# Attention and feed-forward blocks on eight cores: the second batch's state combination, update and unit 1's key masks on GpSimd between the halves, VectorE's maxima in one run

## Chip, cores and metric

One Trainium2 chip, the same program on 8 cores, each with 2 of the 16 sequences. The metric is the time of one execution on the device in microseconds, which is that of the slowest core. Cores don't exchange data.

## What is computed

Each sequence has 256 tokens of width 128, and goes through four steps:

```python
x = x + attention_a(layernorm(x))      # causal, 16 heads of 8, no bias
x = x + ffn(layernorm(x))
x = x + attention_b(layernorm(x))      # not causal, gamma, beta, biases, maximum subtracted
x = x + ffn(layernorm(x))
# ffn: gf = sigmoid(net(mean over tokens)), then three cycles of
    tf = sigmoid(w4 . gelu(w3 . gelu(w2 . gelu(w1 . out))))          # one number per token
    coupling = 0.1 + range * (0.7 * gf + 0.3 * tf - 0.5) * 2
    out = out + coupling * twist(out)                                # twist(twist(x)) = -x
```

## The kernel before, in words

A core's two sequences are called batches 0 and 1 (`NB` = 2); X holds them as four tiles of 128 tokens by 128. The program has two halves (p = 0, 1), each an attention over both batches and a feed-forward. In an attention the 16 heads go in groups of 4, so there are 4 units to a batch (g = 0 to 3) and 8 to a half. The text counts the units of the second half from 0; in the code they belong to B = NB (batch 0) and B = NB + 1 (batch 1).

Work on one unit: TensorE makes queries and keys from the normalised input (`make_qk`); ScalarE and VectorE bring them from PSUM as a high part and a low part (`high_parts`, `low_parts`); keys are copied once per head with the other heads' rows cleared (`mask_k_dve` or `mask_k_pool` for three heads, `mask_k_act` for the fourth; tile `km`). TensorE then computes scores for the maxima in four pieces (`scores_for_max`, line 361), VectorE takes their maxima (`maxima`, line 569) and spreads them over `mw` (`spread_maxima`), TensorE transposes `mw` (`turn_max`, line 374), ScalarE puts the result in as a row of the queries (`max_row`). Only then are the scores proper computed (`scores`, line 393), the exponentials taken on ScalarE, and multiplied with V (`times_v`). Three PSUM banks hold the score pieces, so a piece waits until the maximum before the last two is taken.

The feed-forward's first two cycles are not carried out on the state one by one: alpha = 1 - c0 c1 and beta = c0 + c1 (`two_cycles`) combine x and its twist (`combine`: `base` and `tw`), and the third cycle is X = base + c2 tw (`update`). Between the halves, the second batch's feed-forward of the first half still runs while the first batch's attention of the second half starts; then batch 1's input is normalised (`next_norm`, `ln.moments`, `ln.root` on GpSimd, `norm_before`), transposed (`turn_x(B + 1)`, `copy_xh`, `low_x`), and needed in `make_qk` of unit 4.

The order on each engine is written out by hand: each engine has one queue, runs its instructions in that order, and waits on semaphores. TensorE has additional multiplications of zeros (`busy`, line 222) that only keep it active. The lines that matter: VectorE's list between the halves (1443 to 1479), GpSimd's list (1529 to 1538), TensorE's `first_unit` and `second_unit` (1059 to 1093), ScalarE's `first_unit` (1252 to 1260).

Of the kernel before, what the change touches and what calls it, by code (L numbers as in the profile page):

```python
# [81 lines left out]
def allocate(nc, ctx):  # L82
    def sb(name, shape, dt=F32):
        return ctx.enter_context(nc.sbuf_tensor(name, shape, dt))

    S = {"ctx": ctx}
    for name, layout in (("const", CONST), ("wa", WEIGHTS_A), ("wb", WEIGHTS_B), ("wf", WEIGHTS_F)):
        S[name + "_in"] = sb(name + "_in", [P, width(layout)])
        S[name] = views(S[name + "_in"], layout)
    for name, shape, dt in (  # L90
            ("X", [P, NT, D], F32), ("N", [P, NT, D], F32), ("ident_h", [P, P], BF16), ("causal_h", [P, HG, P], BF16), ("zeros_h", [P, 2 * T], BF16),
            ("max_row", [P, HG], F32), ("minus_half", [P, 2], F32), ("ar3", [P, 1], F32), ("ar7", [P, 1], F32), ("cb4", [P, 1], F32), ("gb3", [P, 1], F32),
            ("tiny", [P, 1], F32),
            ("wqkha", [P, 2, G, SL], F32R), ("wqkla", [P, 2, G, SL], F32R),
            ("wqkhb", [P, 2, G, SL], F32R), ("wqklb", [P, 2, G, SL], F32R),

            ("stats", [P, LNS, 2, 6], F32), ("mv", [P, LNS, 2, 2], F32), ("veps", [P, LNS, 2], F32), ("rstd", [P, LNS, 2], F32),

            ("km", [P, G, HG, T], F32R), ("vx", [P, NB, 2, 2 * HG * VB], F32), ("mw", [P, 2, 2, P - SL], F32),
            ("xn", [P, NB, 2, D], F32), ("xnT", [P, NB, T], F32), ("xh", [P, NB, T], F32R), ("xl", [P, NB, T], F32R),  # L100
            ("qk", [P, G, 2, T], F32R), ("rmax", [P, 2, 2, HG], F32), ("probs", [P, 2, HG, 2 * T], F32),
            ("os", [P, 2 * T], F32), ("rec", [P, 4 * 2 * HG], F32), ("y", [P, 2, D], F32), ("yT", [P, T], F32),

            ("nT", [P, NB, T], F32), ("tN", [P, NT, D], F32), ("sums", [P, NB], F32),
            ("gh1", [D // 2, NB], F32), ("gh2", [D // 4, NB], F32), ("gate", [P, NB], F32), ("off", [P, NB], F32),
            ("h1", [P, NB, T], F32), ("h2", [P, NB, HT], F32), ("h3", [64, NB, HT], F32),
            ("w0", [P, NB, 2, D], F32), ("w1_stream", [P, NB, 2, D], F32), ("u_stream", [P, NB, 2, 2, D], F32),
            ("tht", [P, NB, CYCLES, 2], F32), ("ct", [P, NB, CYCLES, 2], F32), ("minus_c", [P, NB, 2], F32),
            ("alpha", [P, NB, 2], F32), ("beta", [P, NB, 2], F32), ("minus_beta", [P, NB, 2], F32),
            ("base", [P, NT, D], F32), ("tw", [P, NT, D], F32)):  # L110
        S[name] = sb(name, shape, dt)
    S["ps"] = ctx.enter_context(nc.psum_tensor("ps", [P, 8, 2 * T], F32))

    def sem(name):
        S[name] = ctx.enter_context(nc.semaphore(name))

    for name in (

            "const_in_sem", "wa_in_sem", "wb_in_sem", "wf_in_sem", "x0_in_sem", "x1_in_sem", "stored",

                        "busy_ready", "zeroed", "max_rowed", "km_rows", "high_a", "low_a", "high_b", "low_b", "consts_h", "f_ready", "wv_ones",

            "ln_sums", "ln_moments", "vepsr", "rsq",

            "lnr", "xt", "xhr", "xlr", "xtr",

            "vg", "vxr", "osb", "ot", "yn", "yt", "ytc", "pj", "res", "normed", "biased",

            "gen", "hi", "lo", "kmr", "kmr2",

            "mr", "mt", "mrow", "kept", "kept2", "pv",

            "mx", "red", "st", "ex", "rec_step"):
        sem(name)
    return S
# [534 lines left out]
def feed_forward_steps(nc, S, p):  # L670
# [31 lines left out]
    ur, updated, twisted, offr, dstep = (by_batch(n) for n in ("u_ready", "updated", "twisted", "off_ready", "dve_step"))  # L702
    counts = S.setdefault("dve_step_counts", [0] * NB)
    rows = [slice(2 * b, 2 * b + 2) for b in range(NB)]

# [127 lines left out]
    def done(instruction, b):  # L835
        counts[b] += 1
        instruction.then_inc(dstep[b], 1)
# [36 lines left out]
    def token_coupling(b, k):  # L874
        dve = nc.vector
        after(dve, tta, b, k + 1, 3)
        done(dve.tensor_scalar(ct[:, b, k, :], tht[:, b, k, :], S["ar3"][:], off[:, b:b + 1], ALU.mult, ALU.add), b)

    def two_cycles(b):

# [39 lines left out]
    def twist(b):  # L920
# [5 lines left out]
            last = pool.tensor_scalar(dst[:, :, to * q:(to + 1) * q], src[:, :, from_ * q:(from_ + 1) * q], sign, None, ALU.mult)  # L926
        last.then_inc(twisted[b], 1)

    step.twist = twist
    step.updated = lambda eng, b: after(eng, updated, b, 1, 1)  # L930
    return step
# [13 lines left out]
def before_norm(p, b):  # L945

    return 2 * NB * p + b
# [6 lines left out]
def run(nc, S, block, pre, ln, att, ffs, out):  # L954
# [27 lines left out]
    def _(pe):  # L982
# [76 lines left out]
        def first_unit(B):  # L1059

            att.scores(B, 0, 0)
            att.make_qk(B, 2)
            att.scores(B, 0, 1)
            att.scores_for_max(B, 1, 0)
            att.scores_for_max(B, 1, 1)
            att.scores(B, 0, 2)
            att.turn_x(B + 1)
            busy(6, 2)
            att.scores_for_max(B, 1, 2)
            att.scores(B, 0, 3)  # L1070
            busy(6, 3)
            att.scores_for_max(B, 1, 3)
            att.make_qk(B, 3)
            att.turn_max(B, 1)
            att.scores_for_max(B, 2, 0)
            att.scores_for_max(B, 2, 1)
            busy(6, 2)
# [125 lines left out]
    def _(act):  # L1203
# [48 lines left out]
        def first_unit(B):  # L1252
            att.exponentials(B, 0, 0)
            high_parts(B, 2)
            for i in range(1, HG):
                att.exponentials(B, 0, i)
            att.copy_xh(B + 1)
            att.mask_k_act(B, 2)
            high_parts(B, 3)
            att.max_row(B, 1)  # L1260

        def feed_forward(p):
            ff = ffs[p]
# [66 lines left out]
    def _(dve):  # L1330
        def norm_before(p, b):
            ln.scaled(before_norm(p, b), b, S["xn"][:, b]).then_inc(S["lnr"], 1)
# [87 lines left out]
        def next_norm(p, b):  # L1420
            ffs[p].updated(dve, b)
            ln.sums(before_norm(p + 1, b), b)
# [29 lines left out]
        att.low_parts(NB, 0, banks[0], (1,))  # L1452
        att.mask_k_dve(NB, 0)
        att.low_parts(NB, 0, banks[0], (0,))
        ffs[0].two_cycles(1)
        att.maxima(NB, 0, 0)
        ffs[0].combine(1, 0)
        att.maxima(NB, 0, 1)
        att.maxima(NB, 0, 2)
        ffs[0].combine(1, 1)  # L1460
        att.maxima(NB, 0, 3)
        att.spread_maxima(NB, 0)
        att.low_parts(NB, 1, banks[1])
        ffs[0].token_coupling(1, 2)
        ffs[0].update(1)
        next_norm(0, 1)
        ln.moments(before_norm(1, 1), twice=True)
        att.mask_k_dve(NB, 1)
        att.copy_v_dve(NB)
        norm_before(1, 1)  # L1470
        att.maxima(NB, 1, 0)
        att.low_parts(NB, 2)
        att.maxima(NB, 1, 1)
        att.maxima(NB, 1, 2)
        att.low_x(NB + 1)
        att.maxima(NB, 1, 3)
        att.spread_maxima(NB, 1)
        att.low_parts(NB, 3)
        maxima(NB, 2)
        for u in range(1, UNITS):  # L1480
            unit(1, u)
        feed_forward(1)
# [13 lines left out]
    @block.gpsimd  # L1496
    def _(pool):
        def unit(p, u):
            (B, g), n2, back = (ahead(p, u, n) for n in (0, 2, -1))
            b, inside, before = B % NB, made_inside(p, u), made_at_end(p, u - 1)  # L1500
            if u == 0:
                att.mask_k_pool(*n2)
            if u == 2:
                att.mask_k_pool(*before)
            if p == 0 and back:
                att.keep_causal_pool(*back, 1)
            if u == 2:
                att.mask_k_pool(*inside)
            elif before:
                att.mask_k_pool(*before)  # L1510
            if p == 0:
                att.keep_causal_pool(B, g, 0)
            if u == 0:
                att.mask_k_pool(*inside)
            if b == 1 and g == 2:
                ln.root(after_norm(p, 0))
            if b == 1 and g == 3:
                ffs[p].twist(0)
            if p and u in (4, 5):
                att.add_bias(NB * p + u - 4)  # L1520
            if p == 0 and b == 0 and g == 2:
                pre.feed_forward_weights()

        pre.clear()
        ln.root(before_norm(0, 0))
        pre.low_parts(pool, "a", (1,))
        ln.root(before_norm(0, 1))
        att.mask_k_pool(0, 1)
        for u in range(UNITS):
            unit(0, u)  # L1530
        pre.low_parts(pool, "b", (0,))
        pre.low_parts(pool, "b", (1,))
        ln.root(after_norm(0, 1))
        ffs[0].twist(1)
        ln.root(before_norm(1, 0))
        ln.root(before_norm(1, 1))
        for u in range(UNITS):
            unit(1, u)
        ln.root(after_norm(1, 1))
        ffs[1].twist(1)  # L1540
# [74 lines left out]
```

## Time and profile before

| | us |
|---|---|
| median of 3 runs (161.8 to 162.1) | 162.05 |
| the profiled execution | 162.6 |
| its span on the slowest core, core 0 | 160.8 |
| spans of all cores | 156.5 to 160.8 |
| busy: TensorE, VectorE, ScalarE, GpSimd | 141.4, 111.0, 92.6, 47.7 |

Busy TensorE is not TensorE at its peak: the zero multiplications (33.0 us) are in it. The part that the change touches is between the halves, some 80 to 103 us after the start of the span. Times in the rows below are microseconds from that start, except where a number is called ns. The granted clock is the share of TensorE's full clock.

### The profile page before, as it was taken

To read this page: it belongs to the slowest core of one execution; us is meant where nothing else is said; L and a number is where in the kernel's file an instruction comes from. 1 tells how busy PE (TensorE), PEld (TensorE's weight loads), DVE (VectorE), ACT (ScalarE), POOL (GpSimd) and SP (SyncE) were. 2 spreads that over 40 slices of the span, in tenths; PEclk is the share of its full clock that TensorE was granted. 3 is DMA by queue.
4 is the path that set the end of the run, shared out by engine and by line. 5 is a ranking of instruction groups with operands and counts; after the bars stand their busy time and mean duration, and the time that the engine had idled before them with its cause. 6 is when DMAs were issued, how large, how long until landed. Compare 5 with 4: busy or idle time off the path is not lost.

```text
span 160.8 us, 2770 instructions; the slowest of 8 cores (156.5 to 160.8 us)
## 1 busy us (share of the span) xinstructions
PE 141.4 (88%) x959; PEld 89.4 (56%) x959; DVE 111.0 (69%) x310; ACT 92.6 (58%) x221; POOL 47.7 (30%) x89
## 2 busy tenths in 40 slices
PE   6579997999999878899994986999999899889980
PEld 2156675677656555365552764877766546446320
DVE  5675969558775436687689998587996704766682
ACT  8215296768875753451574572787886784445230
POOL 7411046476634770501000133033360130040000
PEclk9999999999999999999999598799999999999999
DMA  5720000000000000000000000000000000000101
GB/s 89 219 83 0 0 0 0 4 2 8 0 0 0 0 4 0 0 4 0 0 0 2 0 0 4 0 0 0 0 6 0 0 4 0 2 0 0 37 0 33
DMA packets 1678, 2.01 MB, mean 13 GB/s; under 512 B 128, under 2 KB 1280, under 8 KB 1664
## 3 DMA queue, kind: packets, MB, share of 16 engines
q1 hardware_dynamic: 1664, 1.83, 4.4%
q8 instruction: 8, 0.13, 0.3%
q14 instruction: 6, 0.05, 0.1%
HBM read 1.57 MB, written 0.26 MB: 11 GB/s over the span
## 4 chain that ended last, share of the span: by engine, by line
PE 62%; DVE 19%; ACT 9%; issue 4%; DMA 3%; POOL 1%; SPq 1%; DVEq 0%
PE ps L222 8%; PE ps L412 7%; PE ps L361 7%; PE ps L393 6%; DVE rmax L569 5%; PE ps L374 4%; DMA const_in<-const 3%; ACT probs L494 3%; PE ps L735 2%; PE ps L779 2%; PE ps L390 2%; PE ps L765 2%; PE ps L330 2%; PE ps L331 2%; PE ps L334 2%
## 5 line engine op out<-in xcount | busy, mean ns | idle before, releaser
L494 ACT ACTIVATE probs<-ps 128x384 f32<-128x384 f32 (+1 forms) x64 | 33.4, 542 | 16.0 <-PE ps L393 8.0
L569 DVE TENSOR_REDUCE rmax<-ps 128x2 f32<-128x512 f32 (+1 forms) x56 | 36.6, 686 | 8.5 <-PE ps L365 4.7
L222 PE MATMUL ps<-zeros_h 128*128 128x512 bf16 x103 | 33.0, 428 | 1.4 <-POOL zeros_h L155 1.4
L646 POOL TENSOR_TENSOR km<-qk,const_in 96x512 fp32r<-96x512 f32 (+1 forms) x13 | 16.0, 1234 | 35.5 <-DVE qk L550 18.5
L361 PE MATMUL ps<-km,qk 96*128 96x512 f32 x56 | 23.4, 470 | 0.6 <-ACT km L478 0.3
L256 POOL TENSOR_TENSOR rstd<-veps,minus_half 128x2 f32<-128x2 f32 x8 | 5.7, 717 | 49.5 <-DVE veps L251 49.4
L412 PE MATMUL ps<-probs,vx 128*32 128x256 f32 (+1 forms) x256 | 17.8, 358 | 1.0 <-DVE probs L585 1.0
L393 PE MATMUL ps<-qk,km 128*128 128x256 f32 x64 | 14.9, 334 | 0.7 <-ACT probs L494 0.7
L393 PEld LDWEIGHTS ps<-qk,km 128*128 128x128 f32 x64 | 11.6, 214 | 5.9 <-issue 2.3
L222 PEld LDWEIGHTS ps<-zeros_h 128*128 128x128 bf16 x103 | 9.2, 108 | 9.6 <-issue 5.0
L374 PE MATMUL ps<-const_in,mw 128*32 128x128 f32 x64 | 10.0, 279 | 4.1 <-DVE mw L577 4.0
L655 POOL TENSOR_SCALAR_AFFINE_SELECT probs<-probs 128x256 f32<-128x256 f32 x30 | 11.4, 406 | 6.5 <-ACT probs L494 6.4
L361 PEld LDWEIGHTS ps<-km,qk 96*128 96x128 f32 x56 | 10.5, 201 | 3.4 <-issue 2.1
L813 ACT ACTIVATE h<-ps,wf_in 128x256 f32<-128x256 f32 x12 | 5.5, 473 | 11.9 <-PE ps L742 9.1
L478 ACT ACTIVATE km<-qk,const_in 96x256 fp32r<-96x256 f32 x24 | 11.3, 502 | 0.8 <-DVE qk L548 0.6
L412 PEld LDWEIGHTS ps<-probs,vx 128*32 128x32 f32 x256 | 8.5, 109 | 5.7 <-issue 1.6
L389 PE MATMUL ps<-qk,km 128*128 128x128 f32 x32 | 9.7, 302 | 1.5 <-ACT probs L494 1.5
L548 DVE TENSOR_TENSOR qk<-ps,qk 32x256 fp32r<-32x256 f32 x16 | 6.7, 420 | 4.8 <-ACT qk L464 2.6
L390 PE MATMUL ps<-qk,km 128*128 128x256 f32 x32 | 10.0, 333 | 0.0
L485 ACT ACTIVATE qk<-ps 32x256 fp32r<-32x256 f32 x16 | 6.0, 377 | 6.7 <-PE ps L374 6.2
L374 PEld LDWEIGHTS ps<-const_in,mw 128*32 128x32 f32 x64 | 5.7, 109 | 6.8 <-DVE mw L577 5.0
L550 DVE SCALAR_TENSOR_TENSOR qk<-ps,wb_in,qk 32x256 fp32r<-32x256 f32 x16 | 7.7, 479 | 2.4 <-ACT qk L466 1.9
(132 smaller groups left out, 260.2 us busy)
## 6 DMA issues: line engine op xcount, KB each, us to landing
wf_in<-weights_f SPq DMA_DIRECT2D x1, 436.0 KB, 6.6
wb_in<-weights_b SPq DMA_DIRECT2D x1, 389.0 KB, 7.0
X<-x_in SPq DMA_DIRECT2D x2, 128.0 KB, 3.9
wa_in<-weights_a SPq DMA_DIRECT2D x1, 256.0 KB, 4.7
y_out<-X SPq DMA_DIRECT2D x2, 128.0 KB, 1.9
const_in<-const SPq DMA_DIRECT2D x1, 194.5 KB, 5.2
```

Of the source, the lines that this page charges most:

```text
L222: nc.tensor.matmul(S["ps"][0:rows, bank, :], S["zeros_h"][:, 0:rows], S["zeros_h"][:], start=True, stop=True)
L361: last = pe.matmul(m, qk[0:SL, g, 0, t * P:(t + 1) * P], km[0:SL, g, heads, 0:keys], start=True, stop=True)
L374: last = pe.matmul(TR[SL:P, t * P:(t + 1) * P], mw[:, u % 2, t, :], ident, start=True, stop=True)
L389: pe.matmul(s[:, T:3 * P], km[:, g, i, P:T], q[:, P:T], start=True, stop=True)
L390: last = pe.matmul(s[:, 0:T], km[:, g, i, 0:P], q, start=False, stop=True, skip_group_check=True)
L393: last = pe.matmul(s[:, c * T:(c + 1) * T], km[:, g, i, c * P:(c + 1) * P], q, start=True, stop=True)
L412: last = pe.matmul(O[32 * i:32 * i + 32, n * T + skip:(n + 1) * T], vx[:, b, c, col:col + 32], probs[:, u % 2, i, c * T:(c + 1) * T - skip ...
L478: last = act.activation(km[0:SL, g, i, :], qk[0:SL, g, 1, :].bitcast(F32), ACT.Copy, scale=S["const"]["head_rows"][0:SL, i:i + 1])
L494: act.activation(probs[:, u % 2, i, 0:cols], ST[i % 2][:, 0:cols], ACT.Exp, scale=scale).then_inc(S["ex"], 1)
L569: dve.reduce_max(rmax[:, u % 2, t, heads], MX[n % 3][:, 0:cols].rearrange("p (i k) -> p i k", k=keys), AX).then_inc(S["red"], 1)
L646: pool.tensor_tensor(km[0:SL, g, 0:n, :], qk[0:SL, g, 1, :].bitcast(F32).unsqueeze(1).broadcast_to([SL, n, T]), S["const"]["head_rows"][0: ...
L655: last = pool.affine_select(out=w, in_=w, compare_op=ALU.is_ge, fill=0.0, base=0, pattern=[[0, 2], [1, P]], channel_multiplier=-1)
```

## The change

Four edits, all between the halves:

- two_cycles, combine, the third coupling and the update of batch 1 leave VectorE and are carried out on GpSimd, in its own order: two_cycles_pool in 10 instructions (three tiny ones on 128x2, seven on 128x256, both token tiles at once), update_pool in three. GpSimd waits on a semaphore (`pool_step`) for its own results. two_cycles_pool comes after the root of batch 0's norm, then unit 1's key masks, then update_pool, then the root of batch 1's norm; unit 2's and unit 3's key masks follow as before.
- Unit 1's key masks go from VectorE (three instructions) to GpSimd (one).
- VectorE takes the four maxima of unit 0 one after the other. The copy of V moves up; batch 1's statistics move between unit 1's third and fourth maxima, its normalising behind unit 1's spread, low_x between unit 2's second and third maxima.
- turn_x of batch 1 moves behind turn_max of unit 1 on TensorE, and copy_xh behind max_row of unit 1 on ScalarE.

The core of the diff (a semaphore name and the list of steps left out):

```diff
@@ -702,6 +704,7 @@
     ur, updated, twisted, offr, dstep = (by_batch(n) for n in ("u_ready", "updated", "twisted", "off_ready", "dve_step"))
     counts = S.setdefault("dve_step_counts", [0] * NB)
     rows = [slice(2 * b, 2 * b + 2) for b in range(NB)]
+    coupled = {}
@@ -875,6 +878,7 @@
         dve = nc.vector
         after(dve, tta, b, k + 1, 3)
         done(dve.tensor_scalar(ct[:, b, k, :], tht[:, b, k, :], S["ar3"][:], off[:, b:b + 1], ALU.mult, ALU.add), b)
+        coupled[b, k] = counts[b]
     def two_cycles(b):
@@ -926,6 +930,48 @@
             last = pool.tensor_scalar(dst[:, :, to * q:(to + 1) * q], src[:, :, from_ * q:(from_ + 1) * q], sign, None, ALU.mult)
         last.then_inc(twisted[b], 1)
+    def each(per_token):
+        return per_token.unsqueeze(2).broadcast_to([P, 2, D])
+
+    def pool_done(instruction):
+        S["pool_steps"] = S.get("pool_steps", 0) + 1
+        instruction.then_inc(S["pool_step"], 1)
+
+    def pool_all_done():
+        nc.gpsimd.wait_ge(S["pool_step"], S["pool_steps"])
+
+    def two_cycles_pool(b):
+
+        q = nc.gpsimd
+        c0, c1 = ct[:, b, 0, :], ct[:, b, 1, :]
+        n, tn, t, s = N[:, rows[b], :], tN[:, rows[b], :], tw[:, rows[b], :], base[:, rows[b], :]
+        q.wait_ge(dstep[b], coupled[b, 1])
+        q.tensor_tensor(beta[:, b, :], c0, c1, ALU.add)
+        pool_done(q.tensor_tensor(alpha[:, b, :], c0, c1, ALU.mult))
+        pool_all_done()
+        pool_done(q.tensor_scalar(alpha[:, b, :], alpha[:, b, :], -1.0, 1.0, ALU.mult, ALU.add))
+        pool_all_done()
+        q.tensor_tensor(t, tn, each(alpha[:, b, :]), ALU.mult)
+        q.tensor_tensor(s, n, each(alpha[:, b, :]), ALU.mult)
+        pool_done(q.tensor_tensor(n, n, each(beta[:, b, :]), ALU.mult))
+        pool_all_done()
+        q.tensor_tensor(t, t, n, ALU.subtract)
+        q.tensor_tensor(s, s, X[:, rows[b], :], ALU.add)
+        pool_done(q.tensor_tensor(tn, tn, each(beta[:, b, :]), ALU.mult))
+        pool_all_done()
+        pool_done(q.tensor_tensor(s, s, tn, ALU.add))
+
+    def update_pool(b):
+        q = nc.gpsimd
+        c, t = ct[:, b, 2, :], tw[:, rows[b], :]
+        after(q, tta, b, 3, 3)
+        pool_done(q.tensor_scalar(c, tht[:, b, 2, :], S["ar3"][:], off[:, b:b + 1], ALU.mult, ALU.add))
+        pool_all_done()
+        pool_done(q.tensor_tensor(t, t, each(c), ALU.mult))
+        pool_all_done()
+        q.tensor_tensor(X[:, rows[b], :], t, base[:, rows[b], :], ALU.add).then_inc(updated[b], 1)
+
+    step.two_cycles_pool, step.update_pool = two_cycles_pool, update_pool
     step.twist = twist
     step.updated = lambda eng, b: after(eng, updated, b, 1, 1)
     return step
@@ -1064,7 +1110,6 @@
             att.scores_for_max(B, 1, 0)
             att.scores_for_max(B, 1, 1)
             att.scores(B, 0, 2)
-            att.turn_x(B + 1)
             busy(6, 2)
             att.scores_for_max(B, 1, 2)
             att.scores(B, 0, 3)
@@ -1072,6 +1117,7 @@
             att.scores_for_max(B, 1, 3)
             att.make_qk(B, 3)
             att.turn_max(B, 1)
+            att.turn_x(B + 1)
             att.scores_for_max(B, 2, 0)
             att.scores_for_max(B, 2, 1)
             busy(6, 2)
@@ -1254,10 +1300,10 @@
             high_parts(B, 2)
             for i in range(1, HG):
                 att.exponentials(B, 0, i)
-            att.copy_xh(B + 1)
             att.mask_k_act(B, 2)
             high_parts(B, 3)
             att.max_row(B, 1)
+            att.copy_xh(B + 1)
         def feed_forward(p):
             ff = ffs[p]
@@ -1452,31 +1498,25 @@
         att.low_parts(NB, 0, banks[0], (1,))
         att.mask_k_dve(NB, 0)
         att.low_parts(NB, 0, banks[0], (0,))
-        ffs[0].two_cycles(1)
-        att.maxima(NB, 0, 0)
-        ffs[0].combine(1, 0)
-        att.maxima(NB, 0, 1)
-        att.maxima(NB, 0, 2)
-        ffs[0].combine(1, 1)
-        att.maxima(NB, 0, 3)
-        att.spread_maxima(NB, 0)
+        maxima(NB, 0)
         att.low_parts(NB, 1, banks[1])
-        ffs[0].token_coupling(1, 2)
-        ffs[0].update(1)
-        next_norm(0, 1)
-        ln.moments(before_norm(1, 1), twice=True)
-        att.mask_k_dve(NB, 1)
         att.copy_v_dve(NB)
-        norm_before(1, 1)
         att.maxima(NB, 1, 0)
         att.low_parts(NB, 2)
         att.maxima(NB, 1, 1)
         att.maxima(NB, 1, 2)
-        att.low_x(NB + 1)
+        next_norm(0, 1)
+        ln.moments(before_norm(1, 1), twice=True)
         att.maxima(NB, 1, 3)
         att.spread_maxima(NB, 1)
+        norm_before(1, 1)
         att.low_parts(NB, 3)
-        maxima(NB, 2)
+        att.maxima(NB, 2, 0)
+        att.maxima(NB, 2, 1)
+        att.low_x(NB + 1)
+        att.maxima(NB, 2, 2)
+        att.maxima(NB, 2, 3)
+        att.spread_maxima(NB, 2)
         for u in range(1, UNITS):
             unit(1, u)
         feed_forward(1)
@@ -1533,6 +1573,9 @@
         ln.root(after_norm(0, 1))
         ffs[0].twist(1)
         ln.root(before_norm(1, 0))
+        ffs[0].two_cycles_pool(1)
+        att.mask_k_pool(NB, 1)
+        ffs[0].update_pool(1)
         ln.root(before_norm(1, 1))
         for u in range(UNITS):
             unit(1, u)
```

## Rows read from the trace of the kernel before

**Rows 1.** the view of the cores: span and mean granted clock of each core.

```profile
core 0: 160.8 us, clock 0.978
...
core 2: 156.5 us, clock 0.998
```

**Rows 2.** the chain that ended last, core 0: start us, us, what.

```profile
83.97 0.34 DVE base L897
```

**Rows 3.** VectorE in order of time, core 0: start, us, line, operation, [idle before].

```profile
80.03 0.61 DVE L860 SCALAR_TENSOR_TENSOR u_stream<-w_stream,ct,u_stream 128x128 f32<-128x128 f32 x2
...
83.36 0.69 DVE L569 TENSOR_REDUCE rmax<-ps 128x2 f32<-128x512 f32 x1
...
83.97 0.34 DVE L897 SCALAR_TENSOR_TENSOR base<-N,alpha,X 128x128 f32<-128x128 f32 x1
...
85.08 1.28 DVE L569 TENSOR_REDUCE rmax<-ps 128x2 f32<-128x512 f32 x2
...
88.31 0.99 DVE L550 SCALAR_TENSOR_TENSOR qk<-ps,wb_in,qk 32x256 fp32r<-32x256 f32 x2
...
90.31 0.48 DVE L238 BATCH_NORM_STATS2 stats<-X 128x6 f32<-128x128 f32 x2
...
91.19 0.87 DVE L558 TENSOR_SCALAR km<-qk,const_in 96x256 fp32r<-96x256 f32 x3
...
92.08 0.49 DVE L595 TENSOR_TENSOR vx<-ps,wb_in 128x128 f32<-128x128 f32 x2
...
92.49 0.60 DVE L262 TENSOR_SCALAR xn<-X,mv,rstd 128x128 f32<-128x128 f32 x2
...
96.06 0.54 DVE L536 TENSOR_SCALAR xnT<-ps,wb_in 128x256 f32<-128x256 f32 x1
...
96.98 0.68 DVE L569 TENSOR_REDUCE rmax<-ps 128x2 f32<-128x512 f32 x1
```

**Rows 4.** TensorE in order of time, core 0.

```profile
82.83 0.49 PE L361 MATMUL ps<-km,qk 96*128 96x512 f32 x1 [0.15 <-DVE qk L550]
...
88.34 0.62 PE L374 MATMUL ps<-const_in,mw 128*32 128x128 f32 x4 [2.15 <-DVE mw L577]
...
98.48 0.73 PE L361 MATMUL ps<-km,qk 96*128 96x512 f32 x2
...
103.50 0.30 PE L374 MATMUL ps<-const_in,mw 128*32 128x128 f32 x1
```

**Rows 5.** TensorE in order of time, core 2.

```profile
85.38 0.62 PE L374 MATMUL ps<-const_in,mw 128*32 128x128 f32 x4 [2.15 <-DVE mw L577]
...
87.53 0.40 PE L393 MATMUL ps<-qk,km 128*128 128x256 f32 x2
...
95.54 0.73 PE L361 MATMUL ps<-km,qk 96*128 96x512 f32 x2
...
99.28 0.30 PE L374 MATMUL ps<-const_in,mw 128*32 128x128 f32 x1
```

**Rows 6.** stretches, core 0: busy by engine, PEclk the granted clock.

```profile
99.00:102.60 3.60, 3.60 (x14) 3.01 (x14) 2.62 (x5) 1.99 (x4) 0.92 (x1) 0.54 0.02 5
```

**Rows 7.** groups by line and form on GpSimd, core 0: busy us, mean ns.

```profile
L646 POOL TENSOR_TENSOR km<-qk,const_in 96x768 fp32r<-96x768 f32 x6 | 8.8, 1464 | 18.5 <-DVE qk L550 18.5
...
L664 POOL TENSOR_TENSOR X<-X,wb_in 128x256 f32<-128x256 f32 x2 | 1.4, 730 | 0.0
```

**Rows 8.** GpSimd in order of time, core 0.

```profile
1.62 0.19 POOL L159 TENSOR_SCALAR_AFFINE_SELECT max_row<-max_row 128x4 f32<-128x4 f32 x1 [0.24 <-POOL max_row L157]
...
55.30 1.92 POOL L926 TENSOR_SCALAR tN<-N 128x64 f32<-128x64 f32 x4
...
66.70 1.36 POOL L926 TENSOR_SCALAR tN<-N 128x64 f32<-128x64 f32 x4 [0.72 <-DVE N L262]
...
91.36 0.73 POOL L256 TENSOR_TENSOR rstd<-veps,minus_half 128x2 f32<-128x2 f32 x1 [15.19 <-DVE veps L251]
```

**Rows 9.** VectorE in order of time, core 0, earlier stretch.

```profile
55.97 0.69 DVE L585 TENSOR_TENSOR probs<-probs,const_in 128x512 f32<-128x512 f32 x1 [1.61 <-ACT probs L494]
```

More of the change, by code:

```diff
@@ L131, in allocate @@
             "mr", "mt", "mrow", "kept", "kept2", "pv",
+            "pool_step",
             "mx", "red", "st", "ex", "rec_step"):
```

## Prediction

> **What bounds the kernel now.** I read the views in this order. First the cores [rows 1]: core 0 is the slowest, 160.8 us, and core 2, whose TensorE clock was hardly held back (0.998), needed 156.5 us. Then the chain that ended last [rows 2]: between the two halves of the kernel it runs through VectorE, and VectorE's combining of the second batch's state (base, tw) stands in it. Then VectorE's instructions in order of time [rows 3]: from the first maximum at 83.36 us they follow one another with hardly a gap until the third unit's scores are asked for. TensorE waits behind them: its transpose of the first unit's maxima starts at 88.34 after 2.15 us of idling for `mw` [rows 4], and a second pause like it ends shortly before 98.48. So in this stretch of some 15 us VectorE's length sets the time. TensorE pays a second time: from 99.0 to 102.6 core 0 was granted 0.54 of its clock, the lower level of 1.2 GHz, right after TensorE had paused [rows 6]. From the first scores of unit 2 to the transpose of that unit's maxima core 0 took 98.48 to 103.50, 5.02 us [rows 4]; core 2, at full clock, 95.54 to 99.28, 3.74 us [rows 5]. GpSimd, between 76.2 and 94 us, does one short root [rows 8].
>
> **The change part by part.** Units of the second half are counted from 0.
>
> *First maxima.* VectorE loses the two halves of combine. One lasts from 83.97 to 85.08, 1.11 us [rows 3], and the other has the same four instructions: 2.2 us out of the path to the first transpose. The small instructions of two_cycles lay in VectorE's wait for the first scores (scores start 82.83 [rows 4], maximum 83.36 [rows 3]), so dropping them gives nothing. The later scores of this unit come a little behind, and I give back 0.15. The transpose moves from 88.34 to about 86.3.
>
> *Coupling, update, key masks.* VectorE also loses the third coupling with the update (from the end of the low parts, 88.31 + 0.99, to 90.31: 1.0 us) and unit 1's key masks (91.19 to 92.08: 0.9 us) [rows 3]. Normalising (0.60) and low_x (96.06 to 96.98: 0.92) move behind the second transpose [rows 3].
>
> *GpSimd's new work.* It may start once the second coupling of batch 1 is done, at 80.0 (next_u follows it at 80.03 [rows 3]). two_cycles_pool is three small instructions, four waits for its own results and seven instructions over 128x256. No row of the kernel before has exactly these. The nearest large one is the bias addition, 0.73 us, 128x256 with two inputs [rows 7]; from below, the key masks, 1.46 us for 768 columns, also with a spread operand, give 0.49 for 256 columns [rows 7]. The nearest small one is 0.19 us after an own wait of 0.24; from above the root, 0.73 [rows 8]. Taken: 7 x 0.73 + 3 x 0.19 + 4 x 0.24 = 6.6 us, the bias addition being the same shape. Ends: 7 x 0.49 + 0.6 = 4.0 us with free waits; 7 x 0.73 + 3 x 0.73 + 4 x 0.24 = 8.3 us, and 0.6 more for a collision, 8.9 us. So the chain ends at 86.7, between 84.0 and 88.9.
>
> A collision is seen once: the four tN instructions took 1.92 us at 55.30 but 1.36 at 66.70 [rows 8], and at 55.97 VectorE ran a 0.69 us instruction with two inputs in SBUF [rows 9]. That is 0.56 us of GpSimd's time, and VectorE has such an instruction, next_u, at the start of the new chain. The Trainium skill's SBUF — State Buffer, "Who interferes with whom", states that a VectorE instruction with two SBUF inputs and a GpSimd instruction that reads SBUF lock each other out, the second to issue waiting in full; the trace agrees with its 0.56 us. By that rule VectorE's reductions out of PSUM are free beside GpSimd, and the sum gets at most the length of next_u.
>
> *Key masks of unit 1.* They wait on GpSimd's queue behind that chain, and for the low part of the keys, which VectorE now finishes at about 86.3 + 0.5 = 86.75. With 1.46 us they are ready at 88.25. TensorE wants them when it has done what stands between: on core 2 from the transpose at 85.38 to the scores at 87.53 plus 0.24 for those [rows 5], so 2.4 us after 86.3, at 88.7. In the forecast they are hidden with 0.4 us to spare; at the upper end (chain until 88.9, masks until 90.4) they come 1.7 us late, at the lower end they gain nothing. VectorE has done low parts and V's copy (0.99 + 0.49) by 87.75 and now waits: from scores to maximum is 0.53 (82.83 to 83.36), so it goes on at 89.2.
>
> *To the second transpose.* One maximum 0.69, low parts 0.99, two maxima 1.28, statistics to veps 0.88 (90.31 to 91.19), one maximum 0.69 [rows 3], plus some 0.3 for small gaps and the spread: 94.05. The statistics wait for GpSimd's update, which is queued behind the masks: one small instruction, two large ones, two own waits, 2.1 us, done near 90.4; VectorE asks at 92.2, so this wait has 1.8 us to spare.
>
> *The new wait.* GpSimd's root stands ahead of unit 2's key masks in its queue, and its veps is there only at 93.1. Before, those masks needed no such delay. Root 0.73 [rows 8] and masks 1.46 [rows 7] end at 95.4, and the scores of unit 2 start at 95.45 against 98.48: the gain so far is **3.0 us**, although the transpose itself gains more. The moved turn_x, copy_xh and xn lie in this wait: no cost.
>
> *To the third transpose.* VectorE: maxima from 95.98, two 1.28, low_x 0.92, two 1.28, spread: 99.75, which would be 3.75 us earlier than 103.50. TensorE: at full clock 95.45 + 3.74 = 99.2, behind VectorE; with core 0's low clock 95.45 + 5.02 = 100.5, 3.0 us earlier. The new pause of TensorE, from about 92 to 95.4 with only the transposes in it, is at least as long as the one after which the clock fell, so I take the low clock. After this point the order of instructions is as before, nothing waits for anything outside, and the shift reaches the end.
>
> **Forecast.** The profiled execution took 162.6 us (span 160.8 and 1.8 around it), 0.55 above the median of the runs, 162.05. Minus 3.05 it is 159.55, span 157.75; on the median **159.0 us**. All cores show the same VectorE stretch, so the slowest of them should move like core 0.
>
> **Rivals.**
> 1. *The clock does not fall again.* The first pause of 2.15 us [rows 4] all but goes, the second comes some 4 us earlier, and a clock that fell in it could be back when unit 2's scores start; then VectorE sets the third transpose: 3.75 us gained, 158.3. Against it: the long pause that is left. Chance 0.18.
> 2. *GpSimd comes late for unit 1's masks.* Collisions and small instructions at the price of a root: 1.7 us late, everything after it late by that, 160.7. For it: one queue, and only 0.4 us to spare. Between this and the forecast lies every price between; chance 0.20.
> 3. *Slower: GpSimd's large instructions cost twice the bias addition* (1.46 each, two of them also in the update). The chain then ends at 91.8, the masks at 93.3, 4.6 us after TensorE wants them: 1.6 us lost on balance, 163.6. It loses from the point where the chain ends after some 90.2 (86.7 + 0.4 to spare + 3.05), which is 1.23 us per large instruction. Against it: the masks, with a spread operand as well, run at 1.46 for three times the columns. Chance 0.09.
> 4. *It moves nothing*: the third transpose is held by something else that stays at its old place, as copy_xh and low_x now stand later; the gain ends within 0.3 us of zero, 162.0. Against it: low_x ends at about 98.2, ahead of the maxima that are awaited there. Chance 0.05.
>
> **How the numbers follow.** Forecast 0.48 (158.6 to 159.6), rivals as above. From 157.9, a little better than rival 1, to 160.9, which takes in rival 2, the range leaves out rivals 3 and 4 and some edge, under 0.2. Faster by over 0.2% (0.3 us, about what a measurement of this kernel can tell from no change): 0.48 + 0.18 + 0.20 = 0.86; the same 0.05; slower 0.09.
>
> **What would show it.** In the profile after: maxima of the first unit in one run and the first transpose near 86.3 without 2 us of waiting; GpSimd's chain from 80.0 to about 86.7, with 0.7 us for each large instruction; unit 1's scores asked for at 88.7 and not kept by `km` from GpSimd; the second transpose near 94, then TensorE waiting for unit 2's masks until 95.4, released by GpSimd and not VectorE; the granted clock in the 4 us behind that. I am wrong if GpSimd's instructions over 128x256 take over 1 us, if TensorE waits over a microsecond for unit 1's masks, or if the stretch shrinks and the time doesn't.

## Result: slower, and the profile after

The changed kernel takes 164.41 us (163.57 to 164.63), against 162.07 for the kernel before on the same chip: a ratio of 1.0133, 95% interval 1.0106 to 1.0159. The forecast was 159.0, in a range of 157.9 to 160.9. The profiled execution took 164.63 us; its span is 162.9 us, on core 1.

The cores, span and mean granted clock, of the kernel after:

```profile
core 1: 162.9 us, clock 0.948
...
core 3: 158.4 us, clock 0.977
```

Four cores (1, 2, 4 and 7) stand at 162.2 to 162.9 us with a mean clock of 0.947 or 0.948; core 3, with 0.977, at 158.4. In this execution the span goes with the clock that TensorE was granted. The rows that follow are of core 1. VectorE in order of time, for [rows 3]:

```profile
79.97 0.48 DVE L552 SCALAR_TENSOR_TENSOR qk<-ps,wb_in,qk 32x256 fp32r<-32x256 f32 x1 [0.21 <-ACT qk L468]
80.48 2.19 DVE L560 TENSOR_SCALAR km<-qk,const_in 96x256 fp32r<-96x256 f32 x3
...
83.77 2.08 DVE L571 TENSOR_REDUCE rmax<-ps 128x2 f32<-128x512 f32 x3 [0.59 <-PE ps L363]
...
92.20 0.69 DVE L571 TENSOR_REDUCE rmax<-ps 128x2 f32<-128x512 f32 x1 [3.73 <-PE ps L363]
...
95.27 0.49 DVE L240 BATCH_NORM_STATS2 stats<-X 128x6 f32<-128x128 f32 x2
...
97.06 1.73 DVE L264 TENSOR_SCALAR xn<-X,mv,rstd 128x128 f32<-128x128 f32 x2
```

The first row is unit 0's first low part, which was at 80.88 on core 0 before; times counted from it can be compared. The second row is the key to the result: the three key masks of unit 0 take 2.19 us. The same three instructions took 0.87 for unit 1 in [rows 3], and 0.87 or 0.88 for unit 0 on every core before. The three maxima in one run behind them keep 0.69 us each. Far down, the normalising of batch 1, 0.60 in [rows 3], takes 1.73. GpSimd at the same time, for [rows 8]:

```profile
79.16 0.20 POOL L949 TENSOR_TENSOR beta<-ct 128x2 f32<-128x2 f32 x1 [3.90 <-DVE ct L880]
...
79.91 0.61 POOL L954 TENSOR_TENSOR tw<-tN,alpha 128x256 f32<-128x256 f32 x1
...
82.47 0.77 POOL L959 TENSOR_TENSOR base<-base,X 128x256 f32<-128x256 f32 x1
...
83.89 0.73 POOL L962 TENSOR_TENSOR base<-base,tN 128x256 f32<-128x256 f32 x1
87.52 1.46 POOL L648 TENSOR_TENSOR km<-qk,const_in 96x768 fp32r<-96x768 f32 x1 [2.90 <-DVE qk L552]
...
90.08 0.73 POOL L972 TENSOR_TENSOR X<-tw,base 128x256 f32<-128x256 f32 x1
...
96.99 1.46 POOL L648 TENSOR_TENSOR km<-qk,const_in 96x768 fp32r<-96x768 f32 x1
```

The chain (two_cycles_pool, ten instructions) runs from 79.16 to 84.62, 5.5 us, with hardly a gap. VectorE's masks lie wholly beside it, and the normalising at 97.06 lies beside unit 2's masks at 96.99. TensorE, for [rows 4]:

```profile
83.23 0.50 PE L363 MATMUL ps<-km,qk 96*128 96x512 f32 x1 [1.46 <-DVE qk L552]
...
86.64 1.49 PE L224 MATMUL ps<-zeros_h 128*128 128x512 bf16 x3
88.05 1.06 PE L376 MATMUL ps<-const_in,mw 128*32 128x128 f32 x4
...
91.77 0.63 PE L363 MATMUL ps<-km,qk 96*128 96x512 f32 x2
...
97.10 0.62 PE L376 MATMUL ps<-const_in,mw 128*32 128x128 f32 x4 [1.90 <-DVE mw L579]
98.84 0.69 PE L308 MATMUL ps<-const_in,xn 128*128 128x128 f32 x2 [1.12 <-DVE xn L264]
99.18 1.20 PE L363 MATMUL ps<-km,qk 96*128 96x512 f32 x2
...
105.32 0.30 PE L376 MATMUL ps<-const_in,mw 128*32 128x128 f32 x1
```

TensorE, which before waited 0.15 us for the first scores, now idles for 1.46. Behind that its granted clock falls. The stretches, busy time by engine, then the granted clock (PEclk) as the third number from the end, for [rows 6]:

```profile
85.00:91.60 6.60, 6.60 (x25) 4.44 (x25) 3.15 (x8) 3.23 (x6) 3.13 (x4) 0.51 0.00 1
97.00:105.20 8.20, 6.98 (x27) 5.47 (x27) 7.05 (x13) 3.01 (x6) 2.91 (x3) 0.58 0.01 2
```

From 85.0 to 91.6 it is 0.51, the lower level of 1.2 GHz. VectorE's maxima are spread at 86.92, but TensorE's queue still has V's product and three zero multiplications (1.49 us, 0.81 at full clock) ahead of the transpose, which starts at 88.05, 8.1 us after the first low part: later than before (7.5), though VectorE has 2.2 us less to do. Everything up to unit 1's first scores (91.77) runs at the low clock. GpSimd had the masks for them ready at 88.98. At 98.84 TensorE idles 1.12 us more for `xn`, and the second stretch of low clock carries the third transpose to 105.32.

The kernel before had a low stretch in the first place too, but behind its first transpose; core 0 before:

```profile
88.00:91.60 3.60, 3.26 (x16) 2.64 (x16) 3.33 (x14) 1.51 (x4) 0.24 (x1) 0.64 0.00 0
```

And the clock doesn't fall on every core. Core 3 of the kernel after, in the same execution, has masks of 2.19 us and the same pause:

```profile
82.73 0.49 PE L363 MATMUL ps<-km,qk 96*128 96x512 f32 x1 [1.47 <-DVE qk L552]
...
86.20 0.62 PE L376 MATMUL ps<-const_in,mw 128*32 128x128 f32 x4
```

```profile
85.00:91.60 6.60, 6.48 (x40) 4.40 (x40) 5.03 (x12) 5.64 (x11) 3.13 (x4) 1.00 0.01 1
```

It was granted 1.00 there, and its first two transposes come 6.7 and 14.5 us after its first low part (79.46), where core 1's come 8.1 and 17.1. Its third comes after 21.4 us, against 25.4 on core 1 and 22.6 on core 0 before. So most of what the change lost against the kernel before goes with a clock that falls early; e4 below tests it.

### The profile page after: what moved, and what is told of

Same layout as the page of the kernel before. It is cut to its first block, busy times and chain, and to the rows that moved or that the text cites. A ratio compares the mean times of both kernels' runs of the same rounds, so it can differ in the third digit from the quotient of the medians.

```text
span 162.9 us, 2764 instructions; the slowest of 8 cores (158.4 to 162.9 us)
## 1 busy us (share of the span) xinstructions
PE 143.4 (88%) x959; PEld 90.2 (55%) x959; DVE 109.4 (67%) x292; ACT 92.5 (57%) x221; POOL 55.9 (34%) x103
## 4 chain that ended last, share of the span: by engine, by line
PE 65%; DVE 16%; ACT 8%; issue 4%; DMA 3%; POOL 1%; SPq 1%; DVEq 0%
PE ps L363 8%; PE ps L224 8%; PE ps L414 7%; PE ps L395 6%; PE ps L376 4%; DVE rmax L571 4%; DMA const_in<-const 3%; ACT probs L496 2%; PE ps L738 2%; PE ps L782 2%; PE ps L336 2%; PE ps L332 2%; PE ps L392 2%; PE ps L768 2%; PE ps L333 2%
## 5 line engine op out<-in xcount | busy, mean ns | idle before, releaser
L648 POOL TENSOR_TENSOR km<-qk,const_in 96x512 fp32r<-96x512 f32 (+1 forms) x14 | 17.5, 1249 | 34.9 <-DVE qk L552 18.4
L363 PE MATMUL ps<-km,qk 96*128 96x512 f32 x56 | 24.0, 481 | 1.7 <-DVE qk L552 1.5
L480 ACT ACTIVATE km<-qk,const_in 96x256 fp32r<-96x256 f32 x24 | 11.3, 502 | 0.8 <-DVE qk L550 0.6
L880 DVE TENSOR_SCALAR ct<-tht,ar,off 128x2 f32<-128x2 f32 x11 | 3.3, 296 | 8.2 <-ACT tht L831 8.1
```

The costliest lines, as they stand in the source:

```text
L363: last = pe.matmul(m, qk[0:SL, g, 0, t * P:(t + 1) * P], km[0:SL, g, heads, 0:keys], start=True, stop=True)
L480: last = act.activation(km[0:SL, g, i, :], qk[0:SL, g, 1, :].bitcast(F32), ACT.Copy, scale=S["const"]["head_rows"][0:SL, i:i + 1])
L648: pool.tensor_tensor(km[0:SL, g, 0:n, :], qk[0:SL, g, 1, :].bitcast(F32).unsqueeze(1).broadcast_to([SL, n, T]), S["const"]["head_rows"][0: ...
```

## Experiments

Theory A: VectorE's instructions with one source, from SBUF to SBUF (key masks, normalising), and GpSimd's instructions lock each other out, and the pause that this makes for TensorE costs clock on top. Theory B: GpSimd's single queue brings its results too late. Theory C: only the clock. Each ran beside the kernel before on the same chip, the experiments on three different ones; ratios are to that. (The semaphore `kmr` counts the units whose first three key masks are done; UNITS + 1 stands for unit 0.)

| run | us | ratio (95%) |
|---|---|---|
| the change | 164.41 | 1.0133 (1.0106 to 1.0159) |
| e1: chain behind unit 0's masks | 161.30 | 0.9945 (0.9925 to 0.9965) |
| e2: unit 2's masks ahead of the root | 162.41 | 1.0030 (1.0010 to 1.0049) |
| e3: both | 159.93 | 0.9865 (0.9838 to 0.9892) |
| e4: zeros in the pause | 162.71 | 1.0033 (1.0015 to 1.0051) |
| d1: before, GpSimd additions beside the masks | 163.95 | 1.0099 (1.0065 to 1.0133) |
| d2: before, GpSimd memsets beside the masks | 164.17 | 1.0117 (1.0077 to 1.0157) |
| f1: unit 0's masks on ScalarE | 164.52 | 1.0168 (1.0109 to 1.0227) |
| g1: state stays on VectorE | 163.28 | 1.0077 (1.0053 to 1.0101) |
| f3: e3 and zeros | 159.74 | 0.9857 (0.9827 to 0.9887) |
| e5: e3, small instructions first | 158.51 | 0.9789 (0.9767 to 0.9812) |

### e1: GpSimd's chain behind VectorE's masks of unit 0

```diff
         q.wait_ge(dstep[b], coupled[b, 1])
+        q.wait_ge(S["kmr"], UNITS + 1)
```

> The changed kernel with one wait more: GpSimd's chain for the state starts only when VectorE has finished unit 0's key masks. Theory A (the two engines lock each other out: VectorE's one-source instructions inside SBUF, the key masks and the normalising, stand still while GpSimd works, and the pause this makes for TensorE then also costs clock): the three masks take 0.87 us again instead of 2.19, TensorE's pause of 1.46 us before the first scores goes, unit 1's masks come about 0.8 us later than TensorE wants them, the normalising still takes 1.7 us; about 161.5 us, between 160.8 and 162.5. Theory B (the time is lost in GpSimd's one queue: state, then unit 1's masks, then root, then unit 2's masks, each late for TensorE): everything on that queue starts 2.3 us later, so 165 to 166 us.

One wait *more* makes the kernel 3.1 us faster. VectorE in order of time in e1:

```profile
80.64 0.88 DVE L560 TENSOR_SCALAR km<-qk,const_in 96x256 fp32r<-96x256 f32 x3
...
93.89 1.73 DVE L264 TENSOR_SCALAR xn<-X,mv,rstd 128x128 f32<-128x128 f32 x2
```

The masks are back at 0.88 and the normalising still takes 1.73, and the time is 161.30, with 161.5 expected: as theory A had it. Theory B, by which a later chain can only hurt, falls as the main cause.

### e2 and e3: unit 2's masks ahead of the root

```diff
         ffs[0].update_pool(1)
+        att.mask_k_pool(NB, 2)
         ln.root(before_norm(1, 1))
```

(and not again at the start of `unit(1, 0)`); e3 has the line of e1 too.

> The changed kernel with unit 2's key masks ahead of batch 1's root in GpSimd's queue. Theory A: the normalising takes 0.60 us again instead of 1.73, unit 0's masks still 2.19; unit 2's scores some 1.2 us earlier; about 163.2 us. Theory B: the wait behind the root was the greatest late thing in the queue; over 2 us are gained, 162.2 us or less.

> Both edits: the chain starts behind VectorE's masks of unit 0, and unit 2's key masks stand ahead of the root. Theory A: masks 0.87 and normalising 0.60, both collisions gone, and what was forecast for the change comes back: 159.8 us, between 159.0 and 160.8, faster than before. Theory B: GpSimd's chain starts 2.3 us later and only the wait behind the root is saved: 163 to 164 us.

In e2 the normalising takes 0.60 and unit 0's masks 2.19. It gained 2.0 us, more than theory A's 1.2, less than theory B's figure: the edit takes away the collision and also the wait behind the root, and its time can't part the two. The rows bound the first: in the changed kernel unit 2's masks on GpSimd are done at 98.45 (96.99 + 1.46) and its scores start at 99.18, behind `xn`, so without the collision they could have started at most 0.7 us earlier. The rest of the gain is the order of GpSimd's queue, or the clock. So theory B's wait is real here; but the forecast had it in its sum, and it isn't what the forecast missed. In e3 both collisions are gone; VectorE and TensorE in order of time in e3, core 2:

```profile
81.55 0.88 DVE L560 TENSOR_SCALAR km<-qk,const_in 96x256 fp32r<-96x256 f32 x3
...
94.80 0.60 DVE L264 TENSOR_SCALAR xn<-X,mv,rstd 128x128 f32<-128x128 f32 x2
```

```profile
86.61 0.62 PE L376 MATMUL ps<-const_in,mw 128*32 128x128 f32 x4 [0.25 <-DVE mw L579]
...
89.43 0.71 PE L363 MATMUL ps<-km,qk 96*128 96x512 f32 x2 [0.28 <-issue]
...
94.85 0.62 PE L376 MATMUL ps<-const_in,mw 128*32 128x128 f32 x4 [1.96 <-DVE mw L579]
...
95.65 0.71 PE L363 MATMUL ps<-km,qk 96*128 96x512 f32 x2
```

Masks 0.88, normalising 0.60, and the time is 159.93, with 159.8 expected: 4.5 us less than the change, 2.1 less than before. TensorE idles 0.28 ahead of unit 1's first scores at 89.43; GpSimd's masks for them end at 89.33.

### e4: zeros in TensorE's pause

```diff
         ffs[0].layer2(1, 2)
-        busy(2, 1)
+        busy(2, 7)
         att.scores_for_max(NB, 0, 0)
```

> The changed kernel with seven zero multiplications instead of one ahead of the first scores, which fill TensorE's pause of 1.46 us there and nothing else. Theory A: masks still 2.19 us and normalising 1.73; the clock stays up behind the pause, so the first transpose follows the spread at once (6.7 us after unit 0's first low part instead of 8.1), and about half of the loss against the forecast returns: 161.5 to 162.5 us. Theory C (the low clock is the whole cause, VectorE's longer instructions would have been hidden): nearly all returns, 160 us or less. Theory B: nothing, 164 us or more.

TensorE in order of time and one stretch of e4, core 3:

```profile
83.20 1.69 PE L224 MATMUL ps<-zeros_h 128*128 128x512 bf16 x7
...
88.54 0.62 PE L376 MATMUL ps<-const_in,mw 128*32 128x128 f32 x4
```

```profile
85.00:91.60 6.60, 6.43 (x35) 4.23 (x35) 4.45 (x11) 4.32 (x9) 3.77 (x6) 1.00 0.01 1
```

The masks still take 2.19 us, yet the clock stays at 1.00 from 85.0 to 91.6, and the first transpose comes 6.8 us after the first low part (81.78) instead of 8.1. 1.7 of the lost microseconds return: 162.71 is just above theory A's 161.5 to 162.5 and far from theory C's 160. So the collision costs directly and through the clock: of the 3.1 us that e1 gives back, e4 gives back 1.7 with the masks as long as before, which leaves 1.4 beside the 1.32 by which they are longer.

### d1 and d2: the collision by itself, in the kernel before

```diff
         ln.root(before_norm(1, 0))
+        pool.wait_ge(S["lo"], 2 * G * NB + 1)
+        for i in range(4):
+            pool.tensor_tensor(S["scratch"][:, 4 + 2 * i:6 + 2 * i, :], S["scratch"][:, 0:2, :], S["scratch"][:, 2:4, :], ALU.add)
         ln.root(before_norm(1, 1))
```

d2 has two memsets of 1536 columns in their place. No other work reads the scratch tile or waits for it. Both runs also have one memset of the scratch tile at the kernel's start (0.5 us). On the profiled cores it delays nothing up to this stage by more than the cores differ: the first low part is at 81.12 in d1 and 79.97 in d2, against 80.88 before, and the first transpose follows after 9.0 and 10.2 us, against 7.5.

> The kernel before, and nothing of the change: only four GpSimd additions over 128x256 on a scratch tile that nobody uses, started together with VectorE's three key masks of unit 0. Theory A (lock between the two engines): the masks take 2.0 to 2.2 us instead of 0.87, the first scores come 1.2 us later, TensorE pauses ahead of them, and the time is 163.2 to 164.5 us, though GpSimd keeps nobody waiting by a semaphore. Theory B (GpSimd's queue): masks 0.87 us, 162.1 us.

> The kernel before with two GpSimd memsets of 1536 columns (1.4 us each) on a scratch tile in the same place, which only write. If the lock covers GpSimd's writes too, the masks take 1.4 us more, 2.3 us or so, and the time goes to 163.2 us or more; if it is only for GpSimd's reads, masks 0.87 us and 162.1 us.

VectorE and GpSimd in d1 (core 4), then in d2 (core 0):

```profile
81.64 2.39 DVE L559 TENSOR_SCALAR km<-qk,const_in 96x256 fp32r<-96x256 f32 x3
```

```profile
81.68 2.92 POOL L1539 TENSOR_TENSOR scratch<-scratch 128x256 f32<-128x256 f32 x4 [5.27 <-DVE qk L551]
```

```profile
80.49 3.26 DVE L559 TENSOR_SCALAR km<-qk,const_in 96x256 fp32r<-96x256 f32 x3
```

```profile
80.51 2.84 POOL L1539 MEMSET scratch<- 128x1536 f32 x2 [5.24 <-DVE qk L551]
```

Four GpSimd instructions that touch nothing of the kernel's make the masks 2.39 us long, more than the 2.0 to 2.2 expected, and the kernel before 1% slower. Two memsets, which read nothing, make it 3.26, more than I expected: the masks end 0.4 us after the second memset (83.75 against 83.35). Theory A stands, for GpSimd instructions that read and write and for those that only write. In time d2 can't be told from d1, though its masks are 0.9 us longer; why isn't tested.

### f1: the masks on ScalarE

```diff
-        att.mask_k_dve(NB, 0)                 # VectorE's list
-        att.mask_k_act(NB, 0)                 # ScalarE's list
+        att.mask_k_act(NB, 0, all_heads=True)
```

> The changed kernel with all four key masks of unit 0 on ScalarE, beside the same GpSimd chain. Theory A, for these two engines alone: ScalarE's masks keep their 0.50 us each (some 0.41 apart), the first scores start some 2.6 us after unit 0's first low part (3.3 in the changed kernel, 1.95 before), the normalising still takes 1.73 us, 161.3 to 162.3 us. If GpSimd holds up every engine that reads and writes SBUF beside it, ScalarE's masks grow past 0.6 us each and the time stays at 164 us.

ScalarE and TensorE in f1, core 3, in the profiled execution, which took 166.23 us against 164.41 to 164.54 in the other three and had mean granted clocks of 0.84 to 0.94:

```profile
82.04 1.69 ACT L482 ACTIVATE km<-qk,const_in 96x256 fp32r<-96x256 f32 x4
```

```profile
84.76 0.61 PE L776 MATMUL ps<-h,wf_in 128*64 128x128 f32 x2 [0.86 <-ACT h L823]
```

ScalarE's four masks run 0.42 us apart beside GpSimd's chain: ScalarE isn't held. But the time missed what I expected. The next gelu is queued behind the masks, and TensorE idles 0.86 us for it at 84.76. That a new pause took the old one's place, with a loss of clock on five cores (0.50 to 0.72 from 85.0 to 91.6), is what the rows of this one execution suggest; no run tests it.

### g1: the state stays on VectorE

The change without `two_cycles_pool` and `update_pool`: combine, coupling and update between VectorE's maxima as before.

> The changed kernel without the move of the state: two_cycles, combine, coupling and update stay on VectorE where they were, unit 1's masks on GpSimd and the new order stay. Theory A: unit 0's masks 0.87 us, VectorE has 3.2 us more than with the chain on GpSimd, normalising still 1.73 us; 162 to 163.3 us, so 1 to 2 us worse than the chain started behind the masks (161.3), and better than the change as it is. Theory B (the queue): GpSimd's queue is nearly empty, 161 us or less.

Masks 0.88, normalising 1.73, 163.28 us. Against e1, which has the same collision in the normalising, moving the state to GpSimd is worth 2.0 us. But g1 has a collision that e1 hasn't. Its third coupling, a tiny instruction of 0.29 us, meets GpSimd's masks of unit 1 (87.78 to 89.24):

```profile
88.25 1.02 DVE L880 TENSOR_SCALAR ct<-tht,ar,off 128x2 f32<-128x2 f32 x1
```

So up to 0.7 of the 2.0 us may be this wait. The order and unit 1's masks alone, with these two collisions, are slower than before.

### f3 and e5: what is left

f3 puts `busy(6, 9)` into TensorE's last long pause of e3. In e5 the wait of e1 stands ahead of the seven large instructions, behind the three small ones.

> Both orders (159.9 us) with nine zero multiplications ahead of the second transpose, in TensorE's last long pause (1.96 us of idling there). If the clock is still worth something once the collisions are gone, the stretch behind it runs at full clock and 0.4 us or more are gained, 159.5 us or less; if VectorE alone sets the third transpose there (it was asked for 0.45 us after the spread on the slowest core), 159.6 to 160.0 us.

> Both orders, but GpSimd's three small instructions run ahead of VectorE's masks of unit 0, and only the seven large ones wait for the masks. Theory A: nothing of unit 0's masks is lost (0.87 us), GpSimd's chain ends 0.7 us earlier, unit 1's first scores, which waited some 0.4 us for GpSimd, start 0.4 us earlier: 159.5 us. If unit 1's scores were not really kept by GpSimd: 159.9 us.

f3 can't be told from e3, though on its profiled core the third transpose follows the second after 5.4 us, against 5.8 in e3; it then waits 0.70 us for VectorE. e5 beats both kernels: 158.51 us, 2.1% under before, more than the 159.5 expected. TensorE in e5, core 1:

```profile
86.25 0.62 PE L376 MATMUL ps<-const_in,mw 128*32 128x128 f32 x4
...
88.64 0.63 PE L363 MATMUL ps<-km,qk 96*128 96x512 f32 x2
...
93.97 0.62 PE L376 MATMUL ps<-const_in,mw 128*32 128x128 f32 x4 [1.92 <-DVE mw L579]
...
94.78 0.72 PE L363 MATMUL ps<-km,qk 96*128 96x512 f32 x2
...
99.37 0.30 PE L376 MATMUL ps<-const_in,mw 128*32 128x128 f32 x1 [0.70 <-DVE mw L579]
```

Unit 1's first scores follow with no wait, and the third transpose waits 0.70 us for VectorE's spread. e5 gains 1.4 us on e3, and the spans of the profiled cores differ by 1.3: 0.2 lies ahead of the first low part, 0.6 is what unit 1's scores come earlier, and 0.4 lies between the second and the third transpose, where e3's core 2 was granted 0.57 (96 to 100 us) and e5's core 1 1.00. Behind the third transpose both need 57.5 us. Why the clock stays up on that core isn't settled; core 6 of e5 was granted 0.50 there (95 to 98 us).

## Why the prediction was wrong

Times from the first low part of unit 0 (80.88, 79.97, 81.04 and 80.81 us), on the profiled core:

| | before | forecast | after | e3 | e5 |
|---|---|---|---|---|---|
| first transpose | 7.5 | 5.4 | 8.1 | 5.6 | 5.4 |
| unit 1's first scores | 11.3 | 7.8 | 11.8 | 8.4 | 7.8 |
| second transpose | 17.1 | 13.2 | 17.1 | 13.8 | 13.2 |
| unit 2's first scores | 17.6 | 14.6 | 19.2 | 14.6 | 14.0 |
| third transpose | 22.6 | 18.9 to 19.6 | 25.4 | 19.6 | 18.6 |

- **The step that failed** is the collision, under GpSimd's new work: "the sum gets at most the length of next_u". I asked what VectorE does to GpSimd, and only for VectorE's instructions with two inputs in SBUF. GpSimd was hardly slowed: its seven large instructions took 0.61 to 0.77 us. VectorE was, in instructions with one input. The masks of one unit, instruction by instruction (line 560, min/median/max in ns, kernel after):

```profile
L560 DVE TENSOR_SCALAR km<-qk,const_in x3: 695/765/878, 80.5 to 81.8; 96x256 fp32r<-96x256 f32 x3
```

Each takes about as long as one of GpSimd's instructions, against 0.29 us of spacing in [rows 3]. That is 1.32 us, put at nothing in the sum, at the one place where TensorE was waiting for VectorE; taking it away (e1) gave back 3.1 us. Of the three signs by which I would be wrong none points at this: GpSimd's instructions stayed under 1 us, and TensorE didn't wait for unit 1's masks.

- **"The moved turn_x, copy_xh and xn lie in this wait: no cost"** failed by the same lock: xn and unit 2's masks both start when the root and the spread are done, side by side, and xn grew by 1.13 us. TensorE's turn_x stands ahead of unit 2's scores, so they started 0.7 us after their masks.

- **The row was there.** I read GpSimd's long instructions for a collision, not VectorE's. The kernel before has this in its first microseconds, VectorE and then GpSimd:

```profile
7.09 1.22 DVE L205 CAST causal_h<-const_in 128x512 bf16<-128x512 f32 x1
8.24 0.59 DVE L262 TENSOR_SCALAR xn<-X,mv,rstd 128x128 f32<-128x128 f32 x2
```

```profile
6.95 1.08 POOL L196 TENSOR_TENSOR wqkla<-wa_in,wqkha 128x384 fp32r<-128x384 f32 x1 [0.64 <-ACT wqkha L183]
```

The cast of 512 columns takes 1.22 us and ends 0.28 us after GpSimd's instruction. In the kernel after the cast happens to start first, and then it takes 0.42, and the normalising behind it pays, 1.28 instead of 0.59:

```profile
6.82 0.42 DVE L207 CAST causal_h<-const_in 128x512 bf16<-128x512 f32 x1
7.16 1.28 DVE L264 TENSOR_SCALAR xn<-X,mv,rstd 128x128 f32<-128x128 f32 x2
```

```profile
7.07 1.03 POOL L198 TENSOR_TENSOR wqkla<-wa_in,wqkha 128x384 fp32r<-128x384 f32 x1 [0.75 <-ACT wqkha L185]
```

The Trainium skill's SBUF — State Buffer, "Who interferes with whom", has this case too: copies, casts and tensor_scalar inside SBUF can enter a mode that uses the pair of ports which VectorE shares with GpSimd, and then whoever issues second stands still for the other's whole instruction, while on this chip tensor_reduce never collides. The traces agree: masks 0.88 to 2.19, 2.39 and 3.26 us, maxima 0.69 throughout. They show VectorE waiting; on GpSimd's side these runs show no more than 0.05 us on an instruction. I had weighed only that section's sentence on two inputs.

- **The clock.** That the first pause "all but goes" (rival 1), and the low clock taken for the end of the stretch alone, were wrong: the pause went from 2.15 us at the transpose to 1.46 us at the first scores, and the low clock, which before began behind the first transpose (0.64 from 88.0 to 91.6 on core 0), now began ahead of it. e4 prices this first stretch: 1.7 us.

- **The rivals.** The forecast's sign was wrong, and the slower side came by none of them. Rival 2 and rival 3 put the price on GpSimd's lateness; unit 1's masks were ready at 88.98 on core 1, 2.8 us before their scores.

- **What held.** The bounds of GpSimd's chain (5.5 us, 4.0 to 8.9 forecast, 6.6 taken), the update's reserve (done at 90.81, asked for at 95.27), and VectorE's shorter path. With the collisions gone, e3 and e5 stand within 0.6 us of the forecast in every line of the table, and 159.0 lies between their times. But that agreement is in part luck: both also lack the wait of unit 2's masks behind the root, which the forecast had priced, e3's chain starts later than forecast, and no run has the forecast's own order without the collisions.

## What to carry to other kernels

Before work is moved to GpSimd, list what VectorE does at that very time: the cast and the tensor_scalar instructions from SBUF to SBUF shown here waited for the GpSimd instruction that they met, whatever it worked on, and the reductions from PSUM didn't. Then either let GpSimd wait on a semaphore until VectorE's critical instruction is done, as in e5, or move it into a stretch of PSUM work. And price a delay on the path with the clock behind it, as a range: 1.3 us of lock cost 3.1 in the changed kernel (e1), 1.5 us cost 1.9 in the kernel before (d1), and core 3 of the changed kernel kept its clock behind the same pause.

## What was unexpected in the hardware

GpSimd's memsets hold VectorE as its reads do (3.26 us for 0.87 of masks). VectorE lost 1.32 us beside a chain that itself lost next to nothing (0.66 and 0.77 us where the same two instructions took 0.61 and 0.72 in e3): the rows fit VectorE letting each running instruction end first. And adding a wait, or six multiplications by zero, made the kernel 3.1 and 1.7 us faster.
